# A chain of four graph layers: the Elu take and plain norms on VectorE, whole-row maxima, a new order of the work

**Trace summary.** The page is one execution under the profiler, slowest core; times in us unless marked ns, Lnnn a source line. Parts: engine busy times, 40 slices in busy tenths (PEclk is TensorE's granted clock), DMA queues, the critical chain, the costliest instruction groups (busy, mean ns, idle before and its releaser), DMA issues. The chain is left out here.

```text
span 3457.5 us, 50881 instructions
## 1 busy us (share of the span) xinstructions
PE 3224.4 (93%) x17780; PEld 2302.2 (67%) x17780; DVE 2714.8 (79%) x8079; ACT 1735.3 (50%) x3111; POOL 189.0 (5%) x166
## 2 busy tenths in 40 slices
PE   6899898999999999999998999999998899999997
PEld 4566676667666677766775667766676677776665
DVE  4788788887668888887757888888776888888776
ACT  3544444445554444445564444444556444444554
POOL 0000000000000000000000000000000000000000
PEclk8999999999999999999999999999999999999999
DMA  6100101020100000102010000002100000000000
GB/s 179 49 1 1 50 1 49 1 85 26 37 13 1 1 25 1 37 26 85 13 37 1 1 25 1 37 1 72 40 25 25 1 1 25 1 25 1 1 1 25
DMA packets 43901, 88.88 MB, mean 26 GB/s; under 512 B 5984, under 2 KB 27904, under 8 KB 43648
## 3 DMA queue, kind: packets, MB, share of 16 engines
q1 hardware_dynamic: 43648, 85.65, 7.4%
HBM read 70.96 MB, written 14.68 MB: 25 GB/s over the span
## 5 line engine op out<-in xcount | busy, mean ns | idle before, releaser
L1295 PE MATMUL acc<-feat,p 128*128 128x258 f32 x4096 | 969.7, 388 | 31.0 <-ACT p L1477 29.7
L1295 PEld LDWEIGHTS acc<-feat,p 128*128 128x128 f32 x4096 | 776.6, 192 | 190.7 <-ACT p L1477 49.8
L1477 ACT ACTIVATE p<-xt,st 128x512 f32<-128x512 f32 x640 | 445.9, 720 | 564.7 <-DVE xt L1812 558.2
L1812 DVE SCALAR_TENSOR_TENSOR xt<-s_row,n8t,vu 128x512 f32<-128x512 f32 x768 | 551.3, 745 | 225.8 <-PE vu L1274 191.5
L1334 PE MATMUL vu<-yT,w1h 128*128 128x512 f16 x1536 | 462.0, 383 | 35.4 <-ACT ph L1493 19.8
L1490 ACT ACTIVATE p<-vu,b1c 128x512 f32<-128x512 f32 x384 | 264.0, 687 | 402.2 <-PE vu L1334 396.1
L1618 DVE CUSTOM_DVE_ANT_0 junk<-t_row,mask 128x512 bf16<-128x512 f32 x640 | 404.6, 686 | 1.0
L1505 POOL TENSOR_TENSOR rstd<-vare,neg_half 128x4 f32<-128x4 f32 x160 | 188.3, 1177 | 3261.4 <-DVE vare L1676 3261.4
L1349 PE MATMUL acc<-w2h,ph 128*128 128x256 f16 x1536 | 364.2, 273 | 0.0
L1349 PE MATMUL acc<-w2l,ph 128*128 128x256 f16 x1536 | 364.0, 273 | 0.0
L1272 PE MATMUL vu<-maskT,ident_big 128*128 128x512 fp8e4 x768 | 296.3, 386 | 38.0 <-DVE xt L1812 34.4
(11 more groups left out here) (156 smaller groups left out, 3984.9 us busy)
## 6 DMA issues: line engine op xcount, KB each, us to landing
adj_sb<-in_adj_dram SPq DMA_DIRECT2D x64, 512.0 KB, 4.2
x_in<-in_x_dram SPq DMA_DIRECT2D x8, 1024.0 KB, 5.6
out_dram<-x_cur SPq DMA_DIRECT2D x16, 512.0 KB, 3.0
adj_sb<-in_L_gnn_W_dram SPq DMA_DIRECT2D x6, 1024.0 KB, 6.8
w1h<-w_split SPq DMA_DIRECT2D x9, 512.0 KB, 3.2
w1l<-w_split SPq DMA_DIRECT2D x9, 512.0 KB, 4.3
w2h<-w_split SPq DMA_DIRECT2D x9, 512.0 KB, 6.0
w2l<-w_split SPq DMA_DIRECT2D x9, 512.0 KB, 7.1
```

What stands on the lines that cost most here:

```text
L1295: last = pe.matmul(acc[:, c, 0:R], p32[:, s, c * P:(c + 1) * P], moving(g, a)[:, j, :], start=(j == 0), stop=(j == NC - 1 and a not in (0, ...
L1477: act.activation(p32[:, s, :], xt[:, A % RING, :], ACT.Exp, bias=t_j).then_inc(p_made, 1)
L1812: dve.scalar_tensor_tensor(out=xt[:, A % RING, :], in0=s8_row[g][:, half * HALF:(half + 1) * HALF], scalar=n8t[g][:, j:j + 1], in1=vu[:, T ...
```

**Timings so far.**

| what | value |
|---|---|
| time, median of 3 runs | 3459.56 us (3459.05 to 3459.82) |
| the profiled execution's own time | 3459.41 us |
| its span | 3457.5 us |
| mean granted TensorE clock | 0.974 of full |
| PE busy | 3224.4 us (93%) |
| PE weight load busy | 2302.2 us (67%) |
| PE busy in the first 86.5 us of the span | 55.48 us |
| PE busy in the last 84.0 us of the span | 59.90 us |
| VectorE (DVE) busy | 2714.8 us (79%) |
| ScalarE (ACT) busy | 1735.3 us (50%) |
| of it reading the accumulator of passes 0 and 4 (128 instructions) | 49.9 us |
| of it applying the four norms without affine part (256 instructions) | 132.0 us |
| GpSimd (POOL) busy | 189.0 us (5%) |

**Reference program.**

```python
def graph_attention(h, adj, s, t, values):            # h: 1024 x 256, adj: 1024 x 1024
    e = leaky_relu(s[:, None] + t[None, :], 0.2)      # layers 1-3 add a bias to s
    e = where(adj == 0, -1e9, e)                      # layers 1-3: adj with a diagonal, -inf
    return softmax(e) @ values                        # layer 5: softmax over the other axis

x = plain_norm(x + elu(graph_attention(x, adj, ..., x @ W0)))       # a = 0, "att0"
r = x
for l in range(3):                                                  # a = 1, 2, 3
    h = layernorm(r + graph_attention(r, adj, ..., r), g1[l], beta1[l])
    r = layernorm(h + gelu(h @ W1[l] + b1[l]) @ W2[l] + b2[l], g2[l], beta2[l])
x = plain_norm(x + r)                                               # "outer"
x = plain_norm(x + elu(graph_attention(x, adj, ..., x)))            # a = 4, "att4"
x = plain_norm(x + leaky_relu(graph_attention(x, adj, ..., x @ W3)))  # a = 5, "att5"
# plain_norm(x) = (x - mean(x)) / sqrt(var(x) + 1e-5), over the 256 features
```

**Change tried.**

- The accumulator of passes 0 and 4 is read by VectorE (`take`, into `e1`), four instructions of 256 columns, where ScalarE read it before. VectorE then makes the minimum with zero (`clip`, into `e2`), and ScalarE the exponential of that.
- The norms att0, outer, att4 and att5 are applied by VectorE, (x - mean) * rstd in one instruction for each 256 columns, where ScalarE did so; the small product `nmr` goes.
- A maximum covers all 1024 columns of a row in one instruction; the step that combined two halves goes.
- `PLAN` and `BEGIN` are replaced throughout (one pass, `slot_1`, is shown): steps stand at other places and in other orders.

The waits follow the new owners, and buffers that nothing uses go.

```diff
 PLAN = {
 ...
     "slot_1": [
-        ("plain", 0, ("att0", 1), "D1.667 A1.5 G0.06"),
-        ("elu", 0, (0, 1), "D0.333"),
-        ("stats", 0, ("att0", 1), "D0.667"),
-        ("s8", 1, (0, 1), "A3.5 P1.75"),
-        ("cols", 0, (1, (4, 5)), "D3.5"),
-        ("cols", 0, (1, (6, 7)), "D5.25"),
-        ("split", 0, (1, 1), "D5.5"),
-        ("split", 0, (1, 0), "D5.75"),
-        ("rows", 0, (1, 0), "A9.25 P6.4"),
-        ("rows", 0, (1, 1), "A9.5 P6.8"),
-        ("grab", 1, ("att", 0, 0), "D7.5 A7.5"),
-        ("s8", 0, (1, 0), "A9.75 P8.5"),
-        ("elu", 1, (0, 0), "D9.5"),
-        ("plain", 1, ("att0", 0), "D12.2 A12.25 G10.06"),
-        ("t", 0, (1, 0), "A11.5 P10.667"),
-        ("stats", 1, ("att0", 0), "D11.5"),
-        ("max", 0, (1, 0, (6, 7)), "D12.4"),
-        ("t", 0, (1, 1), "A12.5 P12.5"),
-        ("max", 0, (1, 0, (0, 1)), "D12.6"),
-        ("s8", 0, (1, 1), "A12.75 P12.75"),
-        ("max", 0, (1, 0, (2, 3)), "D12.8"),
-        ("max", 0, (1, 0, (4, 5)), "D13.2"),
-        ("max", 0, (1, 1, (2, 3)), "D13.4"),
-        ("max", 0, (1, 1, (4, 5)), "D13.6"),
-        ("max", 0, (1, 1, (0, 1)), "D13.8"),
-        ("rr", 0, (1,), "A14.333 P14.167"),
-        ("max", 0, (1, 1, (6, 7)), "D14.2"),
-        ("row_term", 0, (1,), "D14.4"),
-        ("diag", 1, (), "D14.6"),
-        ("grab", 1, ("att", 0, 1), "D14.8 A14.667"),
+        ("t", 0, (1, 0), "A1.5 P-0.5"),
+        ("cols", 0, (1, (6, 7)), "D1.333"),
+        ("cols", 0, (1, (4, 5)), "D1.667"),
+        ("rows", 0, (1, 1), "A3.5 P2.333"),
+        ("split", 0, (1, 1), "D2.5"),
+        ("s8", 0, (1, 1), "A7.5 P6.75"),
+        ("t", 0, (1, 1), "A8.5 P7.25"),
+        ("take", 1, ("att", 0, 0), "D7.5"),
+        ("clip", 1, (0, 0), "D9.5"),
+        ("elu", 1, (0, 0), "D12.5 A9.5"),
+        ("max", 0, (1, (2, 3)), "D10.25"),
+        ("s8", 0, (1, 0), "A10.5 P10.5"),
+        ("max", 0, (1, (0, 1)), "D10.5"),
+        ("max", 0, (1, (4, 5)), "D10.75"),
+        ("norm", 1, ("att0", 0), "D14.143 G12.06"),
+        ("stats", 1, ("att0", 0), "D13.333"),
+        ("max", 0, (1, (6, 7)), "D13.667"),
+        ("rr", 0, (1,), "A14.333 P14.2"),
+        ("cols", 1, (1, (2, 3)), "D14.286"),
+        ("row_term", 0, (1,), "D14.429"),
+        ("take", 1, ("att", 0, 1), "D14.571"),
+        ("elu", 1, (0, 1), "D16.5 A14.667"),
+        ("clip", 1, (0, 1), "D14.714"),
+        ("cols", 1, (1, (0, 1)), "D14.857"),
 ...
 BEGIN = {
 ...
-    "slot_1": "-1.273 -1.182 -0.5 0.333 0.667 1.25 1.5 4.5 5.5 6.2 6.6 7.333 7.667 10.333 11.5 12.25",
+    "slot_1": "-1.333 -1.25 -1.083 0.5 1.5 2.667 3.5 4.5 5.5 6.25 6.5 7.5 7.75 10.25 10.75 12.5",
 ...
-                        if name == "grab":
-                            half = rest[2]
-                            act.wait_ge(rinv_made, at(rinv_made, "grab", g, *rest))
-                            if e1_read:
-                                act.wait_ge(ln_plain, e1_read[-1])
-                            for c in range(HC):
-                                k = half * HC + c
-                                act.activation(e1[:, c, :], acc[:, c, 0:D], ACT.Copy, scale=rinv[:, k:k + 1]).then_inc(acc_read, 1)
-                            act.wait_ge(acc_read, at(acc_read, "grab", g, *rest))
-                            act.activation(e2[:, :, :], e1[:, :, :], ACT.Exp).then_inc(elu_exp, 1)
-                        if name == "plain":
-                            kind, half = rest
-                            act.wait_ge(nmr_made, at(nmr_made, "plain", g, *rest))
-                            xs = nodes((feat if kind == "outer" else x_cur)[G], half)
-                            src = e1 if kind in ("att0", "att4") else xs
-                            dst = nodes(x_in[G], half) if kind == "att0" else xs
-                            for c in range(HC):
-                                k = half * HC + c
-                                last = act.activation(dst[:, c, :], src[:, c, :], ACT.Identity, bias=nmr[G][:, k:k + 1],
-                                                      scale=rstd[G][:, k:k + 1])
-                            last.then_inc(ln_plain, 1)
-                            if kind in ("att0", "att4"):
-                                e1_read.append(at(ln_plain, "plain", g, *rest))
+                        if name == "elu":
+                            act.wait_ge(elu_min, at(elu_min, "clip", g, *rest))
+                            act.activation(e2[:, :, :], e2[:, :, :], ACT.Exp).then_inc(elu_exp, 1)
 ...
-                    def maximum(g, a, half, chunks):
-
-
-                        if a == 5:
-                            dve.wait_ge(s8_made, at(s8_made, "s8", g, a, half))
-                        else:
-                            dve.wait_ge(t_made, at(t_made, "t", g, a, half))
+                    def maximum(g, a, chunks):
+
+
+                        for half in range(2):
+                            if a == 5:
+                                dve.wait_ge(s8_made, at(s8_made, "s8", g, a, half))
+                            else:
+                                dve.wait_ge(t_made, at(t_made, "t", g, a, half))
                         if a == 0:
                             dve.wait_ge(mask_made, at(mask_made, "mask", g, chunks[-1]))
                         m = u8((mask if a < 5 else maskT)[g % 2])
                         for c in chunks:
-                            col = c * N + half * HALF
-                            lag(dve.tensor_tensor_reduce(junk[:, c % 2, :], t_row[:, half * HALF:(half + 1) * HALF], m[:, col:col + HALF],
-                                                         1.0, -3e38, ALU.subtract, ALU.max, hmax[:, half, c:c + 1]))
+                            lag(dve.tensor_tensor_reduce(junk[:, c % 2, :], t_row[:, :], m[:, c * N:(c + 1) * N],
+                                                         1.0, -3e38, ALU.subtract, ALU.max, hmax[:, c:c + 1]))
 ...
-                    def norm_shift(g, name, half):
-                        cs = slice(half * HC, (half + 1) * HC)
-                        dve.wait_ge(rstd_made, at(rstd_made, "plain", g, name, half))
-                        dve.scalar_tensor_tensor(out=nmr[g][:, cs], in0=mv[:, cs, 0], scalar=-1.0, in1=rstd[g][:, cs],
-                                                 op0=ALU.mult, op1=ALU.mult).then_inc(nmr_made, 1)
-
                     def norm_apply(g, name, half):
                         dve.wait_ge(rstd_made, at(rstd_made, "norm", g, name, half))
                         xs = nodes((feat if name[0] in "fo" else x_cur)[g], half)
-                        l, k0 = (int(name[3]) - 1, 0) if name[:3] == "att" else (int(name[3]), 3)
-                        for c in range(HC):
-                            last = dve.scalar_tensor_tensor(out=xs[:, c, :], in0=xs[:, c, :], scalar=mv[:, half * HC + c, 0:1],
-                                                            in1=lnc[:, l, k0, :], op0=ALU.subtract, op1=ALU.mult)
-                        link(last)
-                        for c in range(HC):
-                            k = half * HC + c
-                            last = dve.scalar_tensor_tensor(out=xs[:, c, :], in0=xs[:, c, :], scalar=rstd[g][:, k:k + 1],
-                                                            in1=lnc[:, l, k0 + 1, :], op0=ALU.mult, op1=ALU.add)
+                        if name in ("att0", "att4", "outer", "att5"):
+                            src = e1 if name in ("att0", "att4") else xs
+                            dst = nodes(x_in[g], half) if name == "att0" else xs
+                            for c in range(HC):
+                                k = half * HC + c
+                                last = dve.tensor_scalar(dst[:, c, :], src[:, c, :], mv[:, k, 0:1], rstd[:, k:k + 1],
+                                                         ALU.subtract, ALU.mult)
+                        else:
+                            l, k0 = (int(name[3]) - 1, 0) if name[:3] == "att" else (int(name[3]), 3)
+                            for c in range(HC):
+                                last = dve.scalar_tensor_tensor(out=xs[:, c, :], in0=xs[:, c, :], scalar=mv[:, half * HC + c, 0:1],
+                                                                in1=lnc[:, l, k0, :], op0=ALU.subtract, op1=ALU.mult)
+                            link(last)
+                            for c in range(HC):
+                                k = half * HC + c
+                                last = dve.scalar_tensor_tensor(out=xs[:, c, :], in0=xs[:, c, :], scalar=rstd[:, k:k + 1],
+                                                                in1=lnc[:, l, k0 + 1, :], op0=ALU.mult, op1=ALU.add)
                         last.then_inc(ln_made, 1)
                         dve.wait_ge(ln_made, at(ln_made, "norm", g, name, half))
 ...
                             if kind == "ffn":
                                 last = dve.scalar_tensor_tensor(out=feat[g][:, k, 0:D], in0=acc[:, c, 0:D], scalar=1.0 / WSCALE,
```

(181 more changed lines are left out.)

915 lines of the change are left out of this document (352 added, 563 removed), and 26 rows, old and new, of the table BEGIN.

**After the run.** Slower: a run takes 0.64% more time than it did.

The changed kernel takes 3480.10 us (median; 3479.86 to 3485.52) against 3459.31 us: 20.8 us more, a ratio of 1.0064 with a 95% interval of 1.0049 to 1.0079. It is slower. The profiled execution took 3480.24 us, with a span of 3477.9 us and a mean granted clock of 0.968.

The account below looks back on a forecast made before the run. TensorE was taken to bound the middle passes, VectorE some places around pass 0. Winning 25 us of gaps and 30 us of clock, against some 30 us of extra VectorE time, gave 25 us in all: 3435 us, range 3365 to 3490.

Parts of the forecast that it names:

- TensorE sets the end in the middle passes, and nothing there can be shortened: Feed-forward and middle attention passes: TensorE is busy 85.63 of 86.5 us, which nothing on VectorE or ScalarE can shorten.
- VectorE gets 65 to 115 us more: Passes 0, 4, 5 and outer norm: takes, norms and clips add more than maxima save, net about 65 to 115 us.
- The saving by whole-row maxima: VectorE's maxima: 384 pairs joined into 1024 columns at about 1.22 us each, without combining steps, save 70 to 100 us.
- Some 30 us of that show: Of VectorE's net added time in passes 0, 4, 5 and the outer norm, some 30 us lengthen the kernel.
- The new order wins 25 us of gaps and 30 us of clock: Mostly around the change of pairs and pass 0: shorter TensorE waits for logits and fewer clock drops win 25 and 30 us.
- The strongest way to the other side: Passes where VectorE already limits: most added work shows, clock stays, about 3490 us; chance of slower 0.35.

**Why the prediction was wrong.**

The forecast was 3435 us, faster; measured were 3480.1 us, slower by 0.64%. That lies in the range of 3365 to 3490, but on the other side.

The main cause: the order that was to win time costs time in pass 0, and the passes that gain by the change do not make up for that and for pass 4. Added up over all pairs, pass 0 takes 548.4 us in place of 523.0 and pass 4 411.8 in place of 386.1, together 51.1 us more; all the rest is 30.7 us shorter. In pass 0 TensorE waits 23 to 26 us for logits in each of the six kernels that have the new order, and 5 us in each of the four that have the old one, whatever engine does the takes and norms, with whole-row or half maxima; the pass takes 548 to 566 us in the six and 523 to 541 in the four. In the new order the length of the moved norms and takes is not what holds these passes up: with the plain norms cut to a fraction the kernel took the same time (3480.9 us), and with the takes cut to 16 columns as well it took 3467.5 us, with passes 0 and 4 still 47.6 us longer than before.

In TensorE's time nearly all of the 20.8 us is its clock. In the kernel with the plain norms cut, whose trace has every matmul, TensorE was busy 17.9 us longer than before with as many matmuls, and idle only 2.9 us longer. It was busy at the lower level for 166.9 us, 130.3 before; at either level a large product took as long as before (383 and 384 ns at the upper, 648 and 646 at the lower).

What stays open: the new order is not the only way to lose this time. In the old order the same work makes pass 0 18.2 us longer, by other waits, so on the same work the order's own part is 7.2 us there and 3.6 us in pass 4. In pass 4 order and work are not parted, as the old order with takes, norms and clips on VectorE has it 19.3 us longer too. The clip and the new form of the Elu were not tried apart. The old order with the new work (55.6 us slower with takes and norms, 93 with whole-row maxima, 154 with both) used places picked for these runs, the maxima denser than before, so the 134 us by which the new order beats it on the same work is partly a matter of these places.

- *TensorE sets the end in the middle passes, and nothing there can be shortened.* This held nearly: the rounds of passes 1 to 3 changed by 12.5 of 2114.5 us.
- *VectorE gets 65 to 115 us more.* It got 113. Takes (53.1 us, 54 forecast), norms (88.4, 91) and clips (22.1, 22 to 39) came as forecast, the first two by some luck: single instructions were longer (0.478 us for 0.42, 0.409 for 0.354), but they overlap. The saving by whole-row maxima was mis-sized: 70 to 100 us forecast, 31 measured with that change alone, as halves had been overlapping (0.613 us from start to start, not 0.686 and a read on top).
- *Some 30 us of that show.* Too much, and by kind of work: in the new order 69 us less of norms changed nothing, while 29 us less of takes, cut along with them, gave 13 us. A share of the added busy time was the wrong measure.
- *The new order wins 25 us of gaps and 30 us of clock.* This step failed. With norms and takes cut, so with most of the added work gone, the kernel was still 8 us slower than before, and TensorE was idle for 232.5 us of its fastest run, 233.1 before: hardly a gap was won. The clock went the other way, from 0.974 to 0.968; with the norms cut that is 17.9 us lost where 30 were to be won. The waits for logits, which were to shrink from 34.4 us, grew to 77.4; they are 68.8 us in the new order with the old work.
- *The strongest way to the other side: the added work shows, the clock stays, 3490 us.* The direction came true and the time is near, but by luck: cutting 98 us of the added work gave back 13, and the clock did not stay; it is where the time went.

Why the clock costs more is seen in part in what runs under it. The stretches at the lower clock grew from 183.6 to 225.3 us, and they moved: before, 153 of the large fp32 products into the accumulator ran in them at least in part, with the plain norms cut 278. With the row term put ahead of take and Elu at the end of pass 0, the wait for row terms fell from 21.9 to 6.5 us, yet the kernel took 3488.8 us, with 343 of these products at the lower clock. What decides where the clock falls was not tested by itself.

That idling brings TensorE down to 1.2 GHz is also what the Trainium skill says ("Advanced Engine Details and Errata", Clock Domains: on trn2 the array's clock is gated to 1.2 GHz when idle). The trace agrees: a clock of 0.50 behind waits of 1.36 and 2.60 us at the seam from pass 0 to pass 1.

**What to carry to other kernels.**

Judge a joint change of work and order by the old kernel's time, not by what the new order repairs, and take the two apart before either gets credit. Do it pass by pass: on the same work the new order won 134 us over the whole kernel and lost 10.8 us in passes 0 and 4. Added busy time on an engine that is nearly full costs by its place: the norms were free in the new order, the takes were not. A gap on TensorE is priced by the matmuls that follow it as well as by its length.

**What the runs showed of the hardware that was not expected.**

- At one seam, waits of 1.40, 1.36 and 2.60 us were followed by 16 fp32 products in 6.25 us at clock 0.50. With norms and takes cut the wait behind the row term was 1.88 us, the clock 1.00, and the same 16 took 3.72 us; but there a wait of 2.84 us had already put eight products ahead of the seam at 3.60 us, 2.01 otherwise.
- An fp32 product of 258 columns took 384 ns at the upper clock level and 646 ns at the lower, in the kernel before.
- One maximum of 1024 columns took 1.221 us, two of 512 took 2 x 0.686 us, but back to back they started 1.15 and 2 x 0.613 us apart: joining them saved 0.08 us a pair. The Trainium skill says that a large tile pays the fixed cost of an instruction once ("VectorE: DVE Perf Modes", the section on the errata of trn2); the trace agrees, but by little.
- A VectorE instruction with two per-partition scalars and two operations on 256 columns took 0.409 us, with one of each 0.354 us.
